# Adding up both far tiles on TensorE, and moving the second norm ahead of the gate products, in an attention and expert layer on 8 cores

## The chip, the cores and the metric

The kernel runs on the 8 cores of one Trainium2 chip, each core on its own 256 of 2048 tokens. The metric is the device time of the slowest core in microseconds, as the median of several runs. Each core has TensorE (PE; its weight loads are shown as PEld), VectorE (DVE), ScalarE (ACT), GpSimd (POOL), and SyncE (SP), which here only issues DMAs.

## The reference

The input is normed once. Of the normed rows `xn` an attention block and a mixture of experts are computed, and both are added to the input (cut to what matters):

```python
xn = layernorm(x)
# attention block on xn
h = ln(xn) * ln1_g + ln1_b
q, k, v, gate = h @ qkv_w + qkv_b, sigmoid(h @ gate_w + gate_b)      # 16 heads of 8
OFFSETS = 0..32, 48, 64, 96, 128, 192          # each row attends to rows at these distances behind it
alpha = softmax(q . shift(k, delta) / sqrt(8) + pos_bias)            # over the 38 offsets
out = sum over delta of alpha * shift(v, delta)
x1 = xn + (out * gate) @ out_w + out_b
ffn = gelu(ln(x1) @ fc1_w + fc1_b) @ fc2_w + fc2_b
attn = x1 + ffn
# experts on xn: 8 experts, the best 2 of a row by the router's softmax weigh in
g, u = min(gu[:128], 7), clip(gu[128:], -7, 7)                       # gu = xn @ gate_up[e] + bias
down = ((u + 1) * g * sigmoid(1.702 * g)) @ down_proj[e] + down_bias[e]
y = x + attn + sum over e of w[e] * down
```

## The kernel before

Each engine has one queue of instructions, written out by hand, and starts them in that order; semaphores (`S["..."]`) tie the engines together. All data is float32. A core's 256 own tokens are two tiles `t` of 128.

The offsets 0 to 32 ("near") go over TensorE in banded blocks: `near_max`, `near_shift`, an exponential on ScalarE, `near_transpose` on VectorE, `near_values` on TensorE. The four banks of these (b = 0 to 3) are interleaved with other work. The five offsets 48 to 192 ("far") are done with elementwise products: GpSimd's `far_scores(t)` (L294) multiplies queries with shifted keys, VectorE's `far_score_sum(t)` (L628) adds the 8 products of a head, L637 takes the maximum, and L642 joins it with the near maximum, which TensorE's `maxima_to_tokens` has brought into token order. That step needs `nmask_done` from GpSimd (L322). L643 and L645 form the exponents (`expo_sh`), ScalarE takes the exponentials (L455, L456), and then the weights times the values are formed: `far_values`, on VectorE for the first three offsets of tile 0 and all five of tile 1 (L650), on GpSimd for the last two of tile 0 (L304).

The five products of an offset must be added. For tile 0 TensorE does it: `far_sum` (L839) runs five matmuls of an identity with the products into one bank of PSUM (each float32 matmul shows as two instructions in the trace). For tile 1 VectorE does it in one `tensor_reduce` (L663). L666 and L669 add the two to the near part, L672 and L675 divide by the sum of the weights, TensorE transposes `o` (L912), and L682 adds the value bias and multiplies by the gate: that is `mix_t`, the mix. TensorE projects it with `outw` (L920) into `B_ATTN`, and once more into the sum of the experts (L923). L690 adds the residual (`x1`), L694 and L697 take its mean and variance (`stats2`), ScalarE the root (L465, `sd2_done`), VectorE the reciprocal (L702) and the normed rows `z2` (L706); TensorE transposes them (L929), and `h2_t` is made in two halves, by VectorE (L710) and by ScalarE (L469). Then come `fc1` (L937), the Gelu (L473), `fc2` (L946) and the result (L722).

An expert `e` has five steps. TensorE: `experts_in(e)` (L823), gate and up half. ScalarE: `up_out(e)` (L424) and `glu_out(e)` (L418). `clip(e)` clips the up half, on GpSimd (L330) for e under `POOL_CLIPS`, else on VectorE (L578). VectorE: `times_gate(e)` (L588). GpSimd: `times_weight(e)` (L312). TensorE: `experts_out(e)` (L836), which adds to the bank `B_ACC`.

ScalarE's functions need tables. Its queue ends, in this order, with

```python
                for e in range(3, EXPERTS):
                    up_out(e)
                    glu_out(e)
                A.activation(scratch[:, 3:4], warm[:, 0:1], ACT.Sqrt)

                act.wait_ge(S["stats2"], 1)
                A.activation(sd[:, 0, 0:OWN_TILES], mv[:, 0:OWN_TILES, 1], ACT.Sqrt, bias=EPS
                             ).then_inc(S["sd2_done"], 1)
                A.activation(scratch[:, 2:3], warm[:, 0:1], ACT.Gelu)
```

and the two activations on `scratch` are there to load the root's and the Gelu's table. `B_GU` is five banks of PSUM, so `experts_in(5)` to `(7)` wait until ScalarE has read experts 0 to 2.

Of the kernel before, what the change touches and what calls it, by code (L numbers as in the profile page):

```python
# [34 lines left out]
POOL_CLIPS = 2  # L35
# [27 lines left out]
def build(nc, x_own, x_halo, xt, first_consts, w_first, w_gate, late_consts, router, gate_up, down, down_bias, fc1, fc2, out_w, out, w_rows):  # L63
# [3 lines left out]
    with ExitStack() as ctx:  # L67
# [67 lines left out]
        ofar = sb("ofar", [128, HEADS, HN])  # L135
# [38 lines left out]
        FAR_SUM = bank(B_NTOK, 64, 64 + HEADS * HN)  # L174
# [7 lines left out]
                 "far_exp far_pv far_pv_pool ofar_done far_sum_ps near_part o_add linv_done o_ps o_done o_tr mix_done attn_ps x1_read stats2 sd2_done rs2_done z2_done z2_tr h2_a "  # L182
# [4 lines left out]
        with nc.Block() as block:  # L187
# [44 lines left out]
            def _(pool):  # L232
# [69 lines left out]
                def far_values():  # L302
                    pool.wait_ge(S["far_exp"], 1)
                    P.tensor_tensor(heads_prod[:, 0, 3:5],  # L304
                                    prod[:, 0, 3:5, :, HD].unsqueeze(3).to_broadcast([128, 2, HEADS, HD]),
                                    kvf[:, 5:7, 1, :].rearrange("p f (h d) -> p f h d", d=HD), ALU.mult
                                    ).then_inc(S["far_pv_pool"], 1)
# [171 lines left out]
            def _(dve):  # L479
# [154 lines left out]
                near_transpose(3)  # L634
# [11 lines left out]
                clip(2)  # L646
# [8 lines left out]
                far_values(0, 3)  # L655
                far_values(1, NFAR)
# [14 lines left out]
                dve.wait_ge(S["o_add"], 2)  # L671
# [12 lines left out]
                clip(4)  # L684
                times_gate(2)
                times_gate(3)
                times_gate(4)
# [343 lines left out]
```

## Time and profile before

| | |
|---|---|
| median of 3 runs | 46.29 us (46.22, 46.29, 47.65) |
| the profiled execution | 46.09 us, span of its slowest core (core 4) 44.2 us, 1.9 us around it |
| spans of the 8 cores | 43.7 to 44.2 us |
| granted TensorE clock | 1.000 of full speed on seven cores, 0.996 on one |
| busy: PE, PEld | 36.7 us (83% of the span), 26.3 us (60%) |
| busy: DVE, ACT, POOL | 32.5 us (74%), 28.4 us (64%), 23.0 us (52%) |

The span runs from the first to the last instruction of a core; the time of the execution is the larger number. Busy time says only how much work an engine has; what it waits for is read from the rows with start times.

### The profile page before, as it was taken

How to read it: one execution, taken by the hardware profiler on the slowest of the kernel's cores; microseconds unless marked ns; L12 is line 12 of the kernel's file. 1: busy time of each engine (PE TensorE's matmuls, PEld its weight loads, DVE VectorE, ACT ScalarE, POOL GpSimd, SP SyncE). 2: the span in 40 equal slices, each digit the busy share in tenths (PEclk: the TensorE clock that was granted, in tenths of full speed). 3: DMA queues.
4: the chain of work that ended last, by engine and by line, in shares of the span. 5: the costliest groups of instructions: out<-in, count | busy, mean ns of one | idle time of the engine just before them, and what ended most of it. 6: DMA issues, size and time to landing. Idle time of an engine off the chain costs nothing.

```text
span 44.2 us, 1055 instructions; the slowest of 8 cores (43.7 to 44.2 us)
## 1 busy us (share of the span) xinstructions
PE 36.7 (83%) x370; PEld 26.3 (60%) x370; DVE 32.5 (74%) x88; ACT 28.4 (64%) x67; POOL 23.0 (52%) x43
## 2 busy tenths in 40 slices
PE   0999589999996999499999959979988828999800
PEld 0323046788884868099698449837953224889600
DVE  2003995799979799999689699999999998304310
ACT  0940339799599579999930999993991864690000
POOL 5700429975008899899997440007799266500000
PEclk9999999999999999999999999999999999999999
DMA  0399279898829996698314995740000000000021
GB/s 0 55 331 242 52 214 242 161 188 239 348 101 209 260 250 117 145 278 209 125 51 159 282 297 161 104 145 30 9 0 0 0 0 0 7 15 0 0 70 49
DMA packets 3622, 5.69 MB, mean 129 GB/s; under 512 B 528, under 2 KB 2592, under 8 KB 3616
## 3 DMA queue, kind: packets, MB, share of 16 engines
q1 hardware_dynamic: 3328, 5.42, 48.4%
q10 hardware_dynamic: 288, 0.20, 1.5%
q8 instruction: 3, 0.05, 0.7%
q14 instruction: 3, 0.02, 0.3%
HBM read 4.55 MB, written 0.14 MB: 106 GB/s over the span
## 4 chain that ended last, share of the span: by engine, by line
DVE 40%; PE 21%; ACT 14%; issue 8%; DMA 7%; POOL 4%; POOLq 0%; DVEq 0%
DMA xo<-in_x_own 7%; PE ps L937 4%; PE ps L946 4%; ACT vbd L432 4%; ACT prob L411 4%; DVE th L588 3%; DVE prod L650 3%; PE ps L836 3%; DVE kvf L551 2%; ACT prob L402 2%; DVE kbd L545 2%; PE ps L744 2%; DVE z L706 2%; DVE sfar L631 2%; PE ps L823 2%
## 5 line engine op out<-in xcount | busy, mean ns | idle before, releaser
L312 POOL TENSOR_TENSOR act_w<-th,w_rep 128x256 f32<-128x256 f32 x8 | 6.2, 786 | 6.6 <-DVE th L588 6.6
L823 PE MATMUL ps<-xn_t,gu 128*128 128x256 f32 x32 | 8.0, 389 | 0.0
L823 PEld LDWEIGHTS ps<-xn_t,gu 128*128 128x128 f32 x32 | 5.7, 189 | 0.7
L731 PE MATMUL ps<-warm 128*128 128x512 bf16 x12 | 4.5, 536 | 1.2 <-DVE warm L491 1.2
L836 PE MATMUL ps<-act_w,down_sb 128*128 128x256 f32 x16 | 4.7, 399 | 0.3 <-POOL act_w L312 0.2
L787 PE MATMUL ps<-kbd,qm 128*128 128x256 f32 x16 | 3.9, 388 | 0.4 <-ACT ps L357 0.4
L588 DVE SCALAR_TENSOR_TENSOR th<-th,up 128x256 f32<-128x256 f32 x8 | 4.1, 546 | 0.1
L424 ACT ACTIVATE up<-ps,up_bias 128x256 f32<-128x256 f32 x8 | 3.7, 482 | 0.8 <-PE ps L823 0.8
L418 ACT ACTIVATE th<-ps,wa 128x256 f32<-128x256 f32 x8 | 3.7, 494 | 0.0
L836 PEld LDWEIGHTS ps<-act_w,down_sb 128*128 128x128 f32 x16 | 2.7, 189 | 1.7 <-POOL act_w L312 1.5
L731 PEld LDWEIGHTS ps<-warm 128*128 128x128 bf16 x12 | 1.5, 132 | 3.4 <-issue 1.6
L787 PEld LDWEIGHTS ps<-kbd,qm 128*128 128x128 f32 x16 | 2.9, 189 | 1.0 <-ACT qm L386 0.6
L298 POOL TENSOR_TENSOR prod<-q_tok,kvf 128x640 f32<-128x640 f32 x2 | 3.1, 1550 | 0.2 <-DMA kvf<-kvf 0.2
L573 DVE STREAM_TRANSPOSE prob_t<-prob 128x512 f32<-128x512 f32 x4 | 2.8, 694 | 0.4 <-ACT prob L411 0.4
L874 PE MATMUL ps<-vbd,prob_t 128*32 128x36 f32 x128 | 2.3, 200 | 0.7 <-ACT vbd L432 0.7
L874 PEld LDWEIGHTS ps<-vbd,prob_t 128*32 128x32 f32 x128 | 2.0, 112 | 1.3 <-ACT vbd L432 1.0
L562 DVE TENSOR_REDUCE nmax<-ps 128x8 f32<-128x512 f32 x4 | 2.7, 669 | 0.0
L503 DVE BATCH_NORM_STATS2 stats<-xo 128x6 f32<-128x128 f32 x2 | 0.5, 286 | 2.9 <-DMA xo<-in_x_own 2.9
L402 ACT ACTIVATE prob<-prob 128x512 f32<-128x512 f32 x3 | 1.9, 631 | 0.8 <-DVE prob L567 0.7
L473 ACT ACTIVATE hid<-ps,wa 128x256 f32<-128x256 f32 x4 | 1.8, 473 | 0.8 <-PE ps L937 0.8
L357 ACT COPY ps<-ca 128x512 f32<-128x512 f32 x4 | 2.2, 594 | 0.0
L330 POOL TENSOR_SCALAR up<-up 128x256 f32<-128x256 f32 x2 | 2.1, 1066 | 0.2
(137 smaller groups left out, 84.3 us busy)
## 6 DMA issues: line engine op xcount, KB each, us to landing
gu<-in_gate_up SPq DMA_DIRECT2D x2, 512.0 KB, 9.0
w_rep<-w_rows SPq DMA_DIRECT2D x2, 512.0 KB, 5.9
kvf<-kvf SPq DMA_DIRECT2D x3, 192.0 KB, 3.0
down_sb<-in_down SPq DMA_DIRECT2D x1, 512.0 KB, 7.0
fc_sb<-in_fc SPq DMA_DIRECT2D x2, 256.0 KB, 6.6
ca<-in_first_consts SPq DMA_DIRECT2D x1, 256.0 KB, 6.0
wa<-in_w_first SPq DMA_DIRECT2D x1, 211.0 KB, 3.5
cl<-in_late_consts SPq DMA_DIRECT2D x1, 196.0 KB, 6.9
```

The costliest lines, as they stand in the source:

```text
L298: P.tensor_tensor(heads_prod[:, t], q_tok[:, t, :].rearrange("p (h d) -> p h d", d=HD).unsqueeze(1).to_broadcast([128, NFAR, HEADS, HD]), ...
L312: P.tensor_tensor(act_w[:, e, :], th[:, e, :], w_rep[:, e, :], ALU.mult).then_inc(S["act_done"], 1)
L402: A.activation(prob[:, b, :], prob[:, b, :], ACT.Exp).then_inc(S["near_exp"], 1)
L418: A.activation(th[:, e, :], bank(B_GU[e % len(B_GU)], 0, OWN), ACT.Gelu_apprx_sigmoid, bias=col(C_GU + 2 * e)).then_inc(S["th_done"], 1)
L424: A.activation(up[:, e, :], bank(B_GU[e % len(B_GU)], OWN, 2 * OWN), ACT.Identity, bias=up_bias[:, e:e + 1]).then_inc(S["u_done"], 1)
L573: V.transpose(prob_t[:, SC_BLOCKS * b:SC_BLOCKS * b + SC_BLOCKS].rearrange("p s g w -> p (s g w)"), prob[:, b, :]).then_inc(S["probt_done" ...
L588: V.scalar_tensor_tensor(out=th[:, e, :], in0=th[:, e, :], scalar=TOP, in1=up[:, e, :], op0=ALU.min, op1=ALU.mult).then_inc(S["gu_act"], 1)
L731: last = E.matmul(bank(b), warm[:, 0:128], warm[:], start=True, stop=True, skip_group_check=True)
L787: last = E.matmul(sc[b][:, i].rearrange("p g w -> p (g w)"), qm[:, s].rearrange("p j r -> p (j r)"), kbd[:, :, BLOCK * s:BLOCK * s + WINDO ...
L823: last = E.matmul(bank(B_GU[e % len(B_GU)], OWN * half, OWN * half + OWN), gu[:, e, INNER * half:INNER * half + INNER], xn_t[:], start=Tru ...
L836: return E.matmul(bank(B_ACC, 0, OWN), down_sb[:, e, :], act_w[:, e, :], start=False, stop=(e == EXPERTS - 1), skip_group_check=True)
L874: last = E.matmul(O_NEAR[32 * g:32 * g + 32, t, VB * hg:VB * hg + VB], prob_t[:, s, hg, BLOCK * half:BLOCK * half + BLOCK], vbd[:, s + hal ...
```

## The change

TensorE adds up both far tiles: `far_sum(t)` is called twice, ten matmuls in all, `ofar` and the reduce are gone, and one addition over both tiles takes the place of two. `far_values` is shared out anew: VectorE takes offsets 0 to 3 of tile 0 and 0 to 2 of tile 1, GpSimd the other three. GpSimd does `far_scores(1)` before the mask of the maxima, and clips four experts in place of two, the last three of them behind its far values. On VectorE `near_transpose(3)` moves behind `expo_sh`, and `clip(2)` to `clip(4)` and `times_gate(2)` to `(4)` leave the stretch between there and `x1`. `x1` and the second norm stand directly behind the mix, the gate products 2 and later behind them. On TensorE `maxima_to_tokens` goes ahead of `near_values(3)`, `experts_in(6)` and `(7)` move back, and `experts_out(3)` to `(7)` come later, four of them behind `fc1`. No line of ScalarE's queue is changed.

```diff
-POOL_CLIPS = 2
+POOL_CLIPS = 4
...
-        FAR_SUM = bank(B_NTOK, 64, 64 + HEADS * HN)
+        FAR_SUM = bank(B_NTOK, 64, 64 + OWN_TILES * HEADS * HN)
...
+                far_scores(1)
                 pool.wait_ge(S["near_max"], SC_BANKS)
...
-                far_scores(1)
-
-                for e in range(POOL_CLIPS):
+
+                def clip(e):
...
-                pool.wait_ge(S["sfar_done"], 1)
-                far_values()
+
+                clip(0)
+                far_values(0, 4)
+                far_values(1, 3)
+                for e in range(1, POOL_CLIPS):
+                    clip(e)
...
                 far_score_sum(0)
-                near_transpose(3)
                 far_score_sum(1)
...
-                clip(2)
+                near_transpose(3)
                 dve.wait_ge(S["far_exp"], 1)
...
-                far_values(0, 3)
-                far_values(1, NFAR)
+                far_values(0, 4)
+                far_values(1, 3)
...
-                dve.wait_ge(S["far_pv"], 2)
-                V.tensor_reduce(ofar[:], prod[:, 1].rearrange("p f h n -> p h n f"), AX.X, ALU.add).then_inc(S["ofar_done"], 1)
                 dve.wait_ge(S["near_part"], 1)
-                dve.wait_ge(S["far_sum_ps"], 1)
-                V.tensor_tensor(o_sum[:, 0], o_sum[:, 0], FAR_SUM.rearrange("p (h n) -> p h n", n=HN), ALU.add
+                dve.wait_ge(S["far_sum_ps"], OWN_TILES)
+                V.tensor_tensor(o_sum[:], o_sum[:], FAR_SUM.rearrange("p (t h n) -> p t h n", t=OWN_TILES, n=HN), ALU.add
                                 ).then_inc(S["o_add"], 1)
-                dve.wait_ge(S["ofar_done"], 1)
-                V.tensor_tensor(o_sum[:, 1], o_sum[:, 1], ofar[:], ALU.add).then_inc(S["o_add"], 1)
-                clip(3)
...
-                def far_sum():
+                def far_sum(t):
 
                     pe.wait_ge(S["expo_sh"], 1)
-                    pe.wait_ge(S["far_pv"], 1)
-                    pe.wait_ge(S["far_pv_pool"], 1)
+                    pe.wait_ge(S["far_pv"], t + 1)
+                    pe.wait_ge(S["far_pv_pool"], t + 1)
+                    w = HEADS * HN
                     for f in range(NFAR):
-                        last = E.matmul(FAR_SUM, ident, prod[:, 0, f].rearrange("p h n -> p (h n)"), start=(f == 0),
-                                        stop=(f == NFAR - 1), skip_group_check=True)
+                        last = E.matmul(FAR_SUM[:, w * t:w * t + w], ident, prod[:, t, f].rearrange("p h n -> p (h n)"),
+                                        start=(t == 0 and f == 0), stop=(f == NFAR - 1), skip_group_check=True)
                     last.then_inc(S["far_sum_ps"], 1)
```

The order of TensorE's queue from the last near bank to the transposes of `o`. A row gives the line, the operation, output and inputs, and how many follow each other. Before:

```order
L874 MATMUL ps<-vbd,prob_t 32x36 x32
L861 MATMUL ps<-nmax_m,cl 32x16 x8
L823 MATMUL ps<-xn_t,gu 128x256 x4
L832 MATMUL ps<-w_t,db 128x256
L845 MATMUL ps<-prod,xo 128x144 x5
L823 MATMUL ps<-xn_t,gu 128x256 x4
L912 MATMUL ps<-xo,o 128x128 x2
```

The same place of TensorE's queue in the changed kernel, where lines are numbered anew (`experts_in` is L821, the near values L873, the far sums L844):

```order
L873 MATMUL ps<-vbd,prob_t 32x36 x16
L860 MATMUL ps<-nmax_m,cl 32x16 x8
L821 MATMUL ps<-xn_t,gu 128x256 x2
L873 MATMUL ps<-vbd,prob_t 32x36 x16
L821 MATMUL ps<-xn_t,gu 128x256 x2
L830 MATMUL ps<-w_t,db 128x256
L844 MATMUL ps<-prod,xo 128x144 x10
L821 MATMUL ps<-xn_t,gu 128x256 x2
L911 MATMUL ps<-xo,o 128x128 x2
```

`near_values(3)` now stands between experts 3 and 4, ten far matmuls stand where five stood, and only `experts_in(5)` is left ahead of the transposes. The rest of TensorE's queue, before:

```order
L823 MATMUL ps<-xn_t,gu 128x256 x2
L920 MATMUL ps<-outw,mix_t 128x128 x2
L923 MATMUL ps<-mix_t,outw 128x256
L836 MATMUL ps<-act_w,down_sb 128x256 x5
L929 MATMUL ps<-xo,z2 128x128 x2
L836 MATMUL ps<-act_w,down_sb 128x256
L937 MATMUL ps<-h2_t,fc1_sb 128x256 x4
L836 MATMUL ps<-act_w,down_sb 128x256 x2
L946 MATMUL ps<-hid,fc2_sb 128x128 x8
```

And the rest of TensorE's queue in the changed kernel, where the experts' outputs are L834:

```order
L821 MATMUL ps<-xn_t,gu 128x256 x2
L917 MATMUL ps<-outw,mix_t 128x128 x2
L920 MATMUL ps<-mix_t,outw 128x256
L821 MATMUL ps<-xn_t,gu 128x256 x2
L834 MATMUL ps<-act_w,down_sb 128x256 x3
L929 MATMUL ps<-xo,z2 128x128 x2
L834 MATMUL ps<-act_w,down_sb 128x256
L937 MATMUL ps<-h2_t,fc1_sb 128x256 x4
L834 MATMUL ps<-act_w,down_sb 128x256 x4
L946 MATMUL ps<-hid,fc2_sb 128x128 x8
```

`experts_in(6)` stands where `experts_in(7)` stood, `experts_in(7)` follows behind the projections, and four outputs in place of two stand between `fc1` and `fc2`. VectorE's queue from the residual to the last gate product, before:

```order
L690 TENSOR_TENSOR x1<-ps,xn_b 128x256
L694 BN_STATS stats<-x1 128x6 x2
L697 BN_AGGR mv<-stats 128x2 x2
L578 TENSOR_SCALAR up<-up 128x256 x2
L702 RECIPROCAL rs<-sd 128x2
L588 SCALAR_TENSOR_TENSOR th<-th,up 128x256
L706 TENSOR_SCALAR z2<-x1,mv,rs 128x128 x2
L588 SCALAR_TENSOR_TENSOR th<-th,up 128x256
L710 TENSOR_SCALAR h2_t<-ps,wa 128x128
L578 TENSOR_SCALAR up<-up 128x256
L588 SCALAR_TENSOR_TENSOR th<-th,up 128x256
```

VectorE's queue in the changed kernel, from the mix to the first of the three pairs of clip (L582) and gate product (L592) that end it:

```order
L680 SCALAR_TENSOR_TENSOR mix_t<-ps,wa,gate_t 128x256
L684 TENSOR_TENSOR x1<-ps,xn_b 128x256
L688 BN_STATS stats<-x1 128x6 x2
L691 BN_AGGR mv<-stats 128x2 x2
L592 SCALAR_TENSOR_TENSOR th<-th,up 128x256
L582 TENSOR_SCALAR up<-up 128x256
L592 SCALAR_TENSOR_TENSOR th<-th,up 128x256
L697 RECIPROCAL rs<-sd 128x2
L700 TENSOR_SCALAR z2<-x1,mv,rs 128x128 x2
L592 SCALAR_TENSOR_TENSOR th<-th,up 128x256
L704 TENSOR_SCALAR h2_t<-ps,wa 128x128
L582 TENSOR_SCALAR up<-up 128x256
```

Two gate products and a clip stand between the statistics and the reciprocal, and from `z2` on four gate products and three clips are still to come, where two products and one clip were.

## Rows read from the trace of the kernel before

**Rows 1.** The chain that ended last, core 4: start us, duration us, what.

```profile
37.23 1.96 PE ps L937 x8
39.20 0.86 PE ps L836 x4
```

**Rows 2.** VectorE in order of time, core 4: start us, duration us, instruction, idle before.

```profile
21.43 0.71 DVE L573 STREAM_TRANSPOSE prob_t<-prob 128x512 f32<-128x512 f32 x1 [0.44 <-ACT prob L411]
22.25 0.90 DVE L631 TENSOR_REDUCE sfar<-prod 128x80 f32<-128x720 f32 x1
...
24.22 0.29 DVE L578 TENSOR_SCALAR up<-up 128x256 f32<-128x256 f32 x1
...
26.55 0.44 DVE L659 TENSOR_TENSOR o_sum<-ps,expo 128x288 f32<-128x288 f32 x1
26.92 1.39 DVE L663 TENSOR_REDUCE ofar<-prod 128x144 f32<-128x720 f32 x1
...
28.86 0.35 DVE L672 RECIPROCAL linv<-o_sum 128x32 f32<-128x32 f32 x1
29.24 0.49 DVE L675 TENSOR_TENSOR o<-o_sum,linv 128x128 f32<-128x128 f32 x2
...
33.13 0.41 DVE L690 TENSOR_TENSOR x<-ps,xn_b 128x256 f32<-128x256 f32 x1
```

**Rows 3.** TensorE in order of time, core 4, same columns.

```profile
21.82 1.04 PE L874 MATMUL ps<-vbd,prob_t 128*32 128x36 f32 x58
...
23.00 2.00 PE L823 MATMUL ps<-xn_t,gu 128*128 128x256 f32 x8
24.92 0.69 PE L832 MATMUL ps<-w_t,db 8*128 8x256 f32 x2
26.09 1.46 PE L845 MATMUL ps<-prod,xo 128*128 128x144 f32 x10 [0.48 <-POOL prod L304]
...
29.96 1.04 PE L823 MATMUL ps<-xn_t,gu 128*128 128x256 f32 x4
30.86 0.71 PE L920 MATMUL ps<-outw,mix_t 128*128 128x128 f32 x4
31.41 0.60 PE L923 MATMUL ps<-mix_t,outw 128*128 128x256 f32 x2
```

**Rows 4.** ScalarE in order of time, core 4, same columns.

```profile
24.34 0.49 ACT L455 ACTIVATE prod<-expo 128x160 f32<-128x160 f32 x1 [1.88 <-DVE expo L645]
...
31.03 0.47 ACT L424 ACTIVATE up<-ps,up_bias 128x256 f32<-128x256 f32 x1 [0.75 <-PE ps L823]
...
31.89 1.28 ACT L462 ACT_TABLE_LOAD   x1
...
34.38 0.20 ACT L465 ACTIVATE sd<-mv 128x2 f32<-128x2 f32 x1 [0.99 <-DVE mv L697]
34.60 1.28 ACT L467 ACT_TABLE_LOAD   x1
...
36.67 0.46 ACT L469 ACTIVATE h_t<-ps,wa 128x128 f32<-128x128 f32 x1 [0.58 <-PE ps L929]
```

**Rows 5.** GpSimd in order of time, core 4, same columns.

```profile
20.19 1.54 POOL L298 TENSOR_TENSOR prod<-q_tok,kvf 128x640 f32<-128x640 f32 x1
21.84 2.21 POOL L330 TENSOR_SCALAR up<-up 128x256 f32<-128x256 f32 x2
...
35.30 0.76 POOL L312 TENSOR_TENSOR act_w<-th,w_rep 128x256 f32<-128x256 f32 x1 [0.82 <-DVE th L588]
...
38.04 0.73 POOL L312 TENSOR_TENSOR act_w<-th,w_rep 128x256 f32<-128x256 f32 x1 [0.76 <-DVE th L588]
```

**Rows 6.** VectorE in order of time, gate products of experts 5 and 6.

```profile
34.82 0.40 DVE L588 SCALAR_TENSOR_TENSOR th<-th,up 128x256 f32<-128x256 f32 x1
...
36.06 0.41 DVE L588 SCALAR_TENSOR_TENSOR th<-th,up 128x256 f32<-128x256 f32 x1
```

**Rows 7.** All instructions of line 706, nanoseconds shortest/median/longest.

```profile
L706 DVE TENSOR_SCALAR z<-x,mv,rs x2: 333/538/742, 35.1 to 35.4; 128x128 f32<-128x128 f32 x2
```

More of the change, by code:

```diff
@@ L134, in build @@
         linv = sb("linv", [128, OWN_TILES, HEADS])
-        ofar = sb("ofar", [128, HEADS, HN])
         o_sum = sb("o_sum", [128, OWN_TILES, HEADS, HN])
@@ L181, in build @@
                  "near_exp nmask_done probt_done v_ps v_done far_ps far_ev far_shift far_bias far_prod sfar_sum sfar_done ntok_ps expo_sh expo_done "
-                 "far_exp far_pv far_pv_pool ofar_done far_sum_ps near_part o_add linv_done o_ps o_done o_tr mix_done attn_ps x1_read stats2 sd2_done rs2_done z2_done z2_tr h2_a "
+                 "far_exp far_pv far_pv_pool far_sum_ps near_part o_add linv_done o_ps o_done o_tr mix_done attn_ps x1_read stats2 sd2_done rs2_done z2_done z2_tr h2_a "
                  "h2_b fc1_ps hid_done fc2_ps outs_ps sum_done y_done w_tr wt_done w_stored wrep_in0 wrep_in1 gu_ps u_done th_done "
@@ L300, in far_scores, with far_values @@
                             "p f (h d) -> p f h d", d=HD), ALU.mult).then_inc(S["far_prod"], 1)
-                def far_values():
+                def far_values(t, f):
                     pool.wait_ge(S["far_exp"], 1)
[L304 to L307, printed above, removed]
+                    P.tensor_tensor(heads_prod[:, t, f:NFAR],
+                                    prod[:, t, f:NFAR, :, HD].unsqueeze(3).to_broadcast([128, NFAR - f, HEADS, HD]),
+                                    kvf[:, 4 * t + 2 + f:4 * t + 2 + NFAR, 1, :].rearrange("p f (h d) -> p f h d", d=HD),
+                                    ALU.mult).then_inc(S["far_pv_pool"], 1)
                 def times_weight(e):
@@ L661, in _ @@
                                 ).then_inc(S["near_part"], 1)
[L662 to L663 removed]
                 dve.wait_ge(S["near_part"], 1)
[L665 to L666 removed]
+                dve.wait_ge(S["far_sum_ps"], OWN_TILES)
+                V.tensor_tensor(o_sum[:], o_sum[:], FAR_SUM.rearrange("p (t h n) -> p t h n", t=OWN_TILES, n=HN), ALU.add
                                 ).then_inc(S["o_add"], 1)
[L668 to L671 removed]
+                dve.wait_ge(S["o_add"], 1)
                 V.reciprocal(linv[:], o_sum[:, :, :, HD]).then_inc(S["linv_done"], 1)
@@ L683, in _ @@
                                        op1=ALU.mult).then_inc(S["mix_done"], 1)
[L684 to L687, printed above, removed]
                 dve.wait_ge(S["xnb_done"], 1)
@@ L698, in _ @@
                 last.then_inc(S["stats2"], 1)
-                clip(5)
-                clip(6)
+                times_gate(2)
+                clip(4)
+                times_gate(3)
                 dve.wait_ge(S["sd2_done"], 1)
                 V.reciprocal(rs[:, 0, 0:OWN_TILES], sd[:, 0, 0:OWN_TILES]).then_inc(S["rs2_done"], 1)
-                times_gate(5)
                 dve.wait_ge(S["rs2_done"], 1)
@@ L707, in _ @@
                                     ).then_inc(S["z2_done"], 1)
-                times_gate(6)
+                times_gate(4)
                 dve.wait_ge(S["z2_tr"], 1)
@@ L711, in _ @@
                                 ).then_inc(S["h2_a"], 1)
+                clip(5)
+                times_gate(5)
+                clip(6)
+                times_gate(6)
                 clip(7)
@@ L900, in _ @@
                 near_values(2)
-                near_values(3)
                 maxima_to_tokens()
                 experts_in(3)
+                near_values(3)
                 experts_in(4)
                 open_sum()
-                far_sum()
+                far_sum(0)
+                far_sum(1)
                 experts_in(5)
-                experts_in(6)
                 for n, t in enumerate((1, 0)):
@@ L913, in _ @@
                 last.then_inc(S["o_tr"], 1)
-                experts_in(7)
+                experts_in(6)
                 pe.wait_ge(S["mix_done"], 1)
                 pe.wait_ge(S["outw_in"], 16)
-                pe.wait_ge(S["u_done"], 5)
-                pe.wait_ge(S["th_done"], 5)
                 for t in range(OWN_TILES):
@@ L923, in _ @@
                 E.matmul(bank(B_ACC, 0, OWN), outw[:], mix_t[:], start=False, stop=False, skip_group_check=True)
-                for e in range(5):
+                experts_in(7)
+                for e in range(3):
                     experts_out(e)
+                pe.wait_ge(S["u_done"], 5)
+                pe.wait_ge(S["th_done"], 5)
                 pe.wait_ge(S["z2_done"], OWN_TILES)
@@ L929, in _ @@
                     E.transpose(bank(B_Z2[t], 0, 128), z2[:, t, :], ident).then_inc(S["z2_tr"], 1)
-                experts_out(5)
+                experts_out(3)
                 pe.wait_ge(S["h2_a"], 1)
@@ L938, in _ @@
                              start=True, stop=True).then_inc(S["fc1_ps"], 1)
-                for e in range(6, EXPERTS):
+                for e in range(4, EXPERTS):
                     last = experts_out(e)
```

## The prediction

> **What bounds the kernel now.** I read the chain of waits first, from its end. It ends in TensorE's queue: `fc1` at 37.23, two experts' outputs at 39.20, and `fc2` behind them at 40.06 (39.20 + 0.86) [rows 1]. So the end is set by when `fc1` starts and by what stands between `fc1` and `fc2`. In front of `fc1` VectorE is the bound: in its order of time, from 22.25 to the gate product at 36.06, almost no row has idle time before it, and the residual starts at 33.13 only because a clip and three gate products stand between it and the mix [rows 2, 6]. TensorE had the projection running from 30.86 [rows 3]: 1.5 us of VectorE's queue lie between its end at 31.57 and `x1`. ScalarE waits 0.99 us for `stats2` with the root's table already loaded, and the Gelu's table is loaded before `h_t` is due (34.60 + 1.28, against 36.67) [rows 4]. Both table loads are hidden, by VectorE's lateness.
>
> All times below are on the clock of the profiled execution: 46.09 us, of which 44.2 are span; it lies 0.2 us under the median of 46.29.
>
> **Part 1, up to the exponentials: a gain of 0.9.** With `far_scores(1)` first, GpSimd starts it where the mask started and ends it at about 21.4 instead of 21.73 (20.19 + 1.54) [rows 5]. VectorE's second score sum no longer stands behind `near_transpose(3)` (21.43 + 0.71), so it starts at about 21.4 and not 22.25 [rows 2]. The near maxima must be there by 22.75: on TensorE 64 near matmuls took 0.9 us from 21.82, so one bank is 0.45, and the maxima 0.3 behind it, in time [rows 3]. The exponentials start at 23.46 and not 24.34 [rows 4]: -0.88. The moved transpose then runs 23.35 to 24.06, beside the exponential, at no cost on VectorE.
>
> **Part 2, the far sums: a loss that eats it.** TensorE now sets the pace. Experts 3 and 4 took 1.92 us for eight instructions (23.00 to 24.92), 0.96 each [rows 3]. Expert 3 ends at about 23.7; `near_values(3)` waits for the transpose until 24.08 and takes 0.47; expert 4 ends at 25.5; the first matmul of the experts' sum took from 24.92 to 25.61, say 0.55 where it follows directly: 26.05. Ten far instructions started 0.13 us apart, (1.46 - 0.29)/9 [rows 3], so twenty last 19 x 0.13 + 0.29 = 2.8: far sums done at 28.87. The values are not late for it: VectorE and GpSimd form them from 24.05 on, 128 + 256 elements at GpSimd and 512 + 384 at VectorE, done by about 26.1 even if the two engines take turns.
>
> VectorE then does one addition of 288 elements from PSUM, priced like L659 at 0.44, and the reciprocal at 0.35, each with 0.02 to wait for the one before: `o` starts at 29.7 and not 29.24 [rows 2]: +0.5. What was removed (the reduce of 1.39, the second addition, two clips) [rows 2] doesn't show, because VectorE stands idle from about 26 to 28.87. The three clips that GpSimd now has, at 1.1 each [rows 5], run from 26.2 to 29.4, under this idle time; were that cover gone, gate product 2 would wait for them.
>
> **Part 3, the residual: a gain of 1.0.** The two gate products ahead of the mix stay, and an expert's input stands ahead of the projection as before. So mix and projection shift by 0.5: L920 at 31.36, done at 32.07 [rows 3]. `x1` starts at 32.1 and not 33.13, and `stats2` is there at 33.3 where it was at 34.34.
>
> **Part 4, the root: a loss of 1.3.** The change calls ScalarE's root and its table kept, and indeed its queue is untouched: the root still stands behind `glu_out(7)` and a table load. But `experts_in(7)` has moved behind the projections. Its place: projection 31.36, the second projection at 31.91 (0.55 later, as 30.86 to 31.41), expert 7 at 32.35, done at 33.4, 1.04 as L823 at 29.96 [rows 3]. ScalarE then repeats what it did from 31.03: up, Gelu of the gate and table load take 31.03 to 33.17, 2.14 us, and the two small activations 0.3 [rows 4]. So the table is there at 35.55, the root runs from 35.66 to 35.86 instead of from 34.38, and the Gelu's table load ends at 37.16. `stats2`, ready at 33.3, waits 2.3 us. Queued behind the root on ScalarE are the Gelu's table and the second half of `h2_t`; behind `sd2_done` on VectorE the reciprocal, `z2`, and four gate products. VectorE's work ahead of that wait (two products, one clip) is done by about 34.9, so it idles for a microsecond.
>
> Both table loads are now on the path at 1.28 each [rows 4]. In the Trainium skill, the page "ScalarE: Activation LUTs" (section What ACT_TABLE_LOAD costs) gives the same 1283 ns but adds a drain of some 1380 ns to each switch. By that the two loads would cost 2.8 us more; here the up half, the Gelu and the start of the load lie within 0.86 us (31.03 to 31.89), and the Gelu's load starts 0.02 us behind the end of the root (34.58, 34.60), so I don't add it.
>
> **Part 5, up to fc1: +0.6 against before.** Reciprocal at 35.9, then `z2`. One of its halves took 742 ns beside a product on GpSimd, the other 333 [rows 7]; now GpSimd has nothing to do, since its products 0 to 3 are over by 35.7, and both end by 36.65. Transposed by 37.1. The other half of `h2_t` waits for the Gelu's table, 37.27 to 37.73; before, 36.67 to 37.13. `fc1` starts at 37.83 and not 37.23: +0.6. VectorE's half, behind gate product 4, ends at 37.6 and is hidden.
>
> **Part 6, outputs 4 to 7 last: another 0.9 at least, 1.7 likely.** Two experts' outputs took 0.86 behind `fc1`'s end [rows 1]; they now start at 39.8, and four take 1.73: `fc2` at 41.5 and not at 40.06, +1.5. That is the floor, if `act_w` 7 is there by 41.1. From 36.62 four gate products, three clips and `h2_t` are to come, and every one feeds a product of GpSimd. If the two engines didn't disturb each other, a pair of clip (0.29) and product (0.40) is 0.7 on VectorE [rows 2, 6], and the last `act_w` is ready at 40.5: in time. But the trace shows them taking turns: product 5 on VectorE ran from 34.82, GpSimd's from 35.30 to 36.06, and VectorE's product 6 began at 36.06, with the second half of `z2` at 742 ns held in between [rows 5 to 7]. Experts 5, 6 and 7 took from 34.82 to 38.77, 1.32 us each [rows 5, 6]. Some of that is `z2` and `h2_t`; priced by turns alone (0.40 + 0.73 + 0.15 for a clip) it is 1.28. From 36.62 four experts are then ready at 41.7 to 41.9. Output 7 follows in 0.45: `fc2` at 42.3, +2.25.
>
> In the Trainium skill, "SBUF — State Buffer" (Who interferes with whom) has the rule behind this: the port pair that VectorE and GpSimd share is an exclusive lock, taken by a VectorE operation with two inputs in SBUF or in a two-port mode, and the later one blocks until the other is done. The longest half of `z2` agrees. By the rule the end is +2.25, without it +1.5, and it speaks against stacking four gate products and four weight products at the end.
>
> **The sum**, read at the points of the path: the exponentials 0.9 early, `o` 0.5 late, `x1` 1.0 early, the root 1.3 late, `fc1` 0.6 late, `fc2` 1.5 to 2.25 late. Behind `fc2` nothing changes. I take 2.25, since the pace of 1.32 is of the very instructions that remain: 46.09 + 2.25 = 48.34, and 0.1 more towards the median gives 48.4. The bounds: 46.09 + 1.5 = 47.6, and 46.09 + 2.9 = 49.0, if TensorE stalls for another 0.3 at the far sums, as it did ahead of the experts' sum, and the pace is 1.4.
>
> **Rivals.**
> The turns don't count: VectorE gets ahead of GpSimd while outputs 4 to 6 keep TensorE busy. Then the floor of part 6 holds: 47.6. For it: clips are short and can slip into gaps. Against: the pace of experts 5 to 7.
>
> The root isn't late: if ScalarE had finished expert 7 when `stats2` arrives at 33.3, `z2` would end at 34.2 and `fc1` start near 35.3, and the end would be set by the turns alone: 34.2 + 5.1 = 39.3 for `act_w` 7, `fc2` at 39.8, 45.9 us, no change. Against: the order of both queues, and expert 7's 1.04 us cannot start before the projections.
>
> Faster, the other side: the same early root, and the last products undisturbed. Then TensorE's own work decides: `fc1` 35.3 to 37.1, four outputs to 38.8, `fc2` 1.1 us earlier than now, 45.0 us. It needs the root before 34.0; from a root later than that the four outputs behind `fc1` take the gain back.
>
> A worse one: TensorE waits 1.7 us for `z2`. Its granted clock is 1.000 of 2.4 GHz throughout now. If it fell to the lower level in that gap, `fc1`, the outputs and `fc2` (2.0 us for `fc1` [rows 1], 1.7 for four outputs, about as much for `fc2`) would double: some 53 us; I give it 0.02. Or a stall at a far sum and a clip on GpSimd that holds up `o` by one 1.1: 49.3.
>
> **Chances.** Forecast 0.57; turns don't count 0.20; root not late, no change 0.08; faster 0.04; worse 0.11. Two per cent is about what can be told from no change here, 45.4 and 47.2. Slower than 47.2 are the forecast, most of the second, and the worse case: 0.86; within 0.10; faster 0.04. The range leaves out the two early-root cases and the far end of the worst: 47.2 to 49.1.
>
> **What the profile after would show.** The exponentials of L455 at about 23.5; twenty far matmuls ending near 28.9, with VectorE idle for 2 to 3 us before its addition; `x1` near 32.1; ScalarE busy with expert 7 when `stats2` comes, the root near 35.7 and both table loads in the chain; `fc1` near 37.8; VectorE's last products and GpSimd's alternating, and TensorE waiting for `act_w` ahead of `fc2`. I am wrong if the root runs before 34.5, or if the last `act_w` is ready before `fc1` ends.

## Result and profile after

The changed kernel takes **49.84 us** (median of 4 runs, 49.59 to 50.22); the kernel before takes 46.36 us beside it (46.22 to 47.65). The ratio is **1.0744, 95% interval 1.0679 to 1.0808**: 3.5 us slower. The forecast was 48.4 with a range up to 49.1. The direction was right, the size too small by 1.4 us. Medians are over all executions, but the ratios and the counts of cores below leave out those in which one die was over 1% longer than the other at a lower clock, or which lay over 1.5% above the fastest of their kernel; with them 13 of 32 cores of the changed kernel had a fallen clock, and 5 of 304 of the kernel before, four of these in one slow die.

The profiled execution took 49.84 us, 48.0 of them span. Core by core (span, mean granted TensorE clock):

```profile
core 4: 46.8 us, clock 1.000
core 5: 47.3 us, clock 0.964
core 6: 48.0 us, clock 0.964
core 7: 47.8 us, clock 1.000
```

Core 4 is the one whose rows stand ahead of the prediction, and its input arrived at 3.98 us in both traces, so its points can be compared directly:

| core 4, start | before | after | shift | predicted |
|---|---|---|---|---|
| exponentials | 24.34 | 23.54 | -0.80 | -0.88 |
| `o` | 29.24 | 30.21 | +0.97 | +0.5 |
| `x1` | 33.13 | 32.65 | -0.48 | -1.0 |
| root | 34.38 | 36.13 | +1.75 | +1.3 |
| `fc1` | 37.23 | 38.31 | +1.08 | +0.6 |
| last `act_w` ready | 38.77 | 41.95 | +3.18 | +3.0 |
| `fc2` | 39.90 | 42.54 | +2.64 | +2.25 |

Core 4 alone would give 46.8 + 1.84 = 48.6 us. The granted clock fell on cores 1, 2, 3, 5 and 6. But core 7, at full clock, ended only 0.2 us ahead of the slowest: its exponentials started at 24.46, 0.92 behind those of core 4. So in this one execution the clock sets only the last 0.2 us. This is the chain of the slowest, core 6 (start, duration, what):

```profile
27.09 2.66 PE ps L844 x20
...
35.24 1.28 ACT L466
36.53 0.20 ACT scratch L466
36.74 0.10 ACT sd L469
36.86 0.17 DVE rs L697
...
37.81 0.61 PE ps L929 x2
38.42 0.85 PE ps L834 x2
39.28 2.83 PE ps L937 x8
42.10 1.73 PE ps L834 x8
43.83 1.80 PE ps L946 x16
```

`fc1` takes 2.83 us here against 1.96 in [rows 1]. The far sums, expert 7 ahead of the root, the root's table and TensorE's last outputs make up the chain; the VectorE work that bounded the kernel before is gone from it.

TensorE of core 4 in order of time (what stands in brackets is idle time and what ended it), answering to [rows 3]:

```profile
24.18 0.71 PE L873 MATMUL ps<-vbd,prob_t 128*32 128x36 f32 x32 [0.41 <-DVE prob_t L577]
24.83 1.13 PE L821 MATMUL ps<-xn_t,gu 128*128 128x256 f32 x4
25.89 0.69 PE L830 MATMUL ps<-w_t,db 8*128 8x256 f32 x2
26.51 2.72 PE L844 MATMUL ps<-prod,xo 128*128 128x144 f32 x20
...
37.30 0.41 PE L929 MATMUL ps<-xo,z 128*128 128x128 f32 x2 [1.56 <-DVE z L700]
...
38.31 1.97 PE L937 MATMUL ps<-h_t,fc_sb 128*128 128x256 f32 x8 [0.16 <-issue]
40.11 1.51 PE L834 MATMUL ps<-act_w,down_sb 128*128 128x256 f32 x6
42.01 0.70 PE L834 MATMUL ps<-act_w,down_sb 128*128 128x256 f32 x2 [0.38 <-POOL act_w L312]
```

The far sums ended at 29.23 and `fc2` waited for GpSimd's last product. VectorE and ScalarE of core 4 around the root, answering to [rows 2] and [rows 4]:

```profile
29.34 0.46 DVE L667 TENSOR_TENSOR o_sum<-o_sum,ps 128x288 f32<-128x288 f32 x1 [3.52 <-PE ps L844]
...
33.63 0.25 DVE L691 BATCH_NORM_AGGREGATE mv<-stats 128x2 f32<-128x6 f32 x2
...
36.35 0.17 DVE L697 RECIPROCAL rs<-sd 128x2 f32<-128x2 f32 x1 [1.09 <-ACT sd L469]
36.55 0.60 DVE L700 TENSOR_SCALAR z<-x,mv,rs 128x128 f32<-128x128 f32 x2
```

```profile
33.87 0.47 ACT L428 ACTIVATE up<-ps,up_bias 128x256 f32<-128x256 f32 x1 [1.03 <-PE ps L821]
34.25 0.47 ACT L422 ACTIVATE th<-ps,wa 128x256 f32<-128x256 f32 x1
34.73 1.28 ACT L466 ACT_TABLE_LOAD   x1
36.02 0.20 ACT L466 ACTIVATE scratch<-warm 128x1 f32<-128x1 bf16 x1
36.13 0.19 ACT L469 ACTIVATE sd<-mv 128x2 f32<-128x2 f32 x1
36.34 1.28 ACT L471 ACT_TABLE_LOAD   x1
```

The statistics were there at 33.88 (33.63 + 0.25) and the root ran 2.25 us later: ScalarE was still at expert 7, whose matmuls now run behind the projections.

### The profile page after: what moved, and what is told of

The parts are those of the page before. It is cut to its first block, busy times and chain, and to the rows that moved or that the text cites. A ratio compares the mean times of both kernels' runs of the same rounds, so it can differ in the third digit from the quotient of the medians.

```text
span 48.0 us, 1074 instructions; the slowest of 8 cores (46.2 to 48.0 us)
## 1 busy us (share of the span) xinstructions
PE 40.1 (83%) x380; PEld 29.2 (61%) x380; DVE 30.2 (63%) x84; ACT 28.6 (59%) x67; POOL 25.7 (53%) x46
## 4 chain that ended last, share of the span: by engine, by line
PE 47%; DVE 22%; ACT 10%; DMA 7%; issue 4%; POOL 4%; DVEq 0%; POOLq 0%
PE ps L821 10%; DMA xo<-in_x_own 7%; PE ps L937 6%; PE ps L844 6%; PE ps L873 5%; PE ps L834 5%; PE ps L946 4%; ACT vbd L436 3%; ACT L466 3%; DVE kvf L555 2%; DVE kbd L549 2%; PE ps L742 2%; PE ps L756 2%; PE ps L729 2%; DVE qm L541 2%
## 5 line engine op out<-in xcount | busy, mean ns | idle before, releaser
L821 PE MATMUL ps<-xn_t,gu 128*128 128x256 f32 x32 | 8.5, 392 | 0.0
L729 PE MATMUL ps<-warm 128*128 128x512 bf16 x12 | 5.4, 622 | 1.2 <-DVE warm L495 1.2
L821 PEld LDWEIGHTS ps<-xn_t,gu 128*128 128x128 f32 x32 | 5.6, 189 | 0.7
L834 PE MATMUL ps<-act_w,down_sb 128*128 128x256 f32 x16 | 4.7, 418 | 0.3 <-POOL act_w L312 0.3
L592 DVE SCALAR_TENSOR_TENSOR th<-th,up 128x256 f32<-128x256 f32 x8 | 4.5, 574 | 0.3
L330 POOL TENSOR_SCALAR up<-up 128x256 f32<-128x256 f32 x4 | 4.3, 1063 | 0.5 <-ACT up L428 0.2
L834 PEld LDWEIGHTS ps<-act_w,down_sb 128*128 128x128 f32 x16 | 3.1, 208 | 1.1 <-POOL act_w L312 0.7
L873 PEld LDWEIGHTS ps<-vbd,prob_t 128*32 128x32 f32 x128 | 2.3, 112 | 2.1 <-ACT vbd L436 1.0
L873 PE MATMUL ps<-vbd,prob_t 128*32 128x36 f32 x128 | 2.7, 200 | 1.1 <-ACT vbd L436 0.7
L937 PE MATMUL ps<-h_t,fc_sb 128*128 128x256 f32 x8 | 3.0, 546 | 0.0
L937 PEld LDWEIGHTS ps<-h_t,fc_sb 128*128 128x128 f32 x8 | 2.2, 295 | 0.9 <-DVE h_t L704 0.4
L844 PE MATMUL ps<-prod,xo 128*128 128x144 f32 x20 | 2.7, 291 | 0.0
L844 PEld LDWEIGHTS ps<-prod,xo 128*128 128x128 f32 x20 | 2.5, 190 | 0.3 <-issue 0.3
```

Source lines behind the costliest of these rows:

```text
L592: V.scalar_tensor_tensor(out=th[:, e, :], in0=th[:, e, :], scalar=TOP, in1=up[:, e, :], op0=ALU.min, op1=ALU.mult).then_inc(S["gu_act"], 1)
L729: last = E.matmul(bank(b), warm[:, 0:128], warm[:], start=True, stop=True, skip_group_check=True)
L821: last = E.matmul(bank(B_GU[e % len(B_GU)], OWN * half, OWN * half + OWN), gu[:, e, INNER * half:INNER * half + INNER], xn_t[:], start=Tru ...
L834: return E.matmul(bank(B_ACC, 0, OWN), down_sb[:, e, :], act_w[:, e, :], start=False, stop=(e == EXPERTS - 1), skip_group_check=True)
L844: last = E.matmul(FAR_SUM[:, w * t:w * t + w], ident, prod[:, t, f].rearrange("p h n -> p (h n)"), start=(t == 0 and f == 0), stop=(f == N ...
L873: last = E.matmul(O_NEAR[32 * g:32 * g + 32, t, VB * hg:VB * hg + VB], prob_t[:, s, hg, BLOCK * half:BLOCK * half + BLOCK], vbd[:, s + hal ...
```

## Experiments

Distances between two points of one core, such as from the exponentials to `o`, don't depend on when a core's input came, so most verdicts rest on them. "Fallen" cores have a mean granted clock under 0.97, "held" ones the rest. For the changed kernel held cores have a median span of 46.6 us, and **9 of 24 were fallen**, two at least in every execution. For the kernel before the held median is 44.0, with 0 of 224 fallen over all its groups of runs.

**Where the far sums' delay comes from.** Tile 1 goes back to VectorE:

```diff
+V.tensor_reduce(ofar[:], prod[:, 1].rearrange("p f h n -> p h n f"), AX.X, ALU.add)
...
 far_sum(0)
-far_sum(1)
```

> The changed kernel with one part undone: the far values of tile 1 are again added by VectorE's reduce (1.39 us), TensorE sums tile 0 alone. Theory A (the twenty matmuls on TensorE are what made `o` late): `far_sum(1)`, 1.3 us of TensorE, is gone, VectorE fills its idle 3.5 us with the reduce, `o` starts near 28.3 instead of 30.2, and everything behind it, the root too, comes 1.7 us sooner: cores whose clock holds end near 45.1 instead of 46.8, 48.1 us in all. Rival B (the late root alone sets the end, whatever `o` does): under 0.3 us.

Measured: 48.99 us (48.89 to 49.07), ratio 1.0631 (1.0502 to 1.0759); 11 of 16 fallen. From the exponentials to `o` it took 5.51 us and not 6.67, and `fc2` came earlier by the same 1.16. It gave back less than expected, since one sum already comes late on TensorE. VectorE of core 7:

```profile
25.70 1.40 DVE L668 TENSOR_REDUCE ofar<-prod 128x144 f32<-128x720 f32 x1 [0.27 <-POOL prod L305]
27.72 0.30 DVE L671 TENSOR_TENSOR o_sum<-o_sum,ps 128x144 f32<-128x144 f32 x1 [0.62 <-PE ps L850]
```

VectorE waits 0.62 for TensorE's sum of tile 0, although ten matmul instructions fewer stand in TensorE's queue. So part of the loss is TensorE's queue ahead of the sums. That part is moved next: the experts' bias sum goes behind the far sums.

```diff
-open_sum()
 far_sum(0)
 far_sum(1)
+open_sum()
```

> The changed kernel with the far sums ahead of the experts' bias sum on TensorE (one matmul pair, 0.62 us). Theory A (TensorE's queue ahead of the far sums sets when `o` starts): far sums 0.6 us sooner, `o` 6.05 us behind the exponentials instead of 6.67, 0.6 us off the whole, 49.3 us. Rival B (the far values on VectorE and GpSimd are what the sums wait for, they end 2.45 us behind the exponentials): under 0.2 us.

Measured: 49.05 us (48.80 to 52.66, 5 runs), ratio 1.0545 (1.0463 to 1.0627); exponentials to `o` 5.85, so -0.8; held cores 46.0. One exchanged line is worth two thirds of what the VectorE reduce gave. TensorE of core 4:

```profile
26.17 2.61 PE L844 MATMUL ps<-prod,xo 128*128 128x144 f32 x20
28.71 0.69 PE L830 MATMUL ps<-w_t,db 8*128 8x256 f32 x2
```

**The early part alone, in the kernel before.** The far sum stays as it was; only GpSimd's order, `near_transpose(3)` and `near_values(3)` move.

```diff
 far_scores(0)
+far_scores(1)
...
-near_transpose(3)
 far_score_sum(1)
```

> The kernel before with part 1 alone: both far scores first on GpSimd, near_transpose(3) behind the exponents, the maxima ahead of near_values(3). Theory A (VectorE's queue is the path from the far scores to the residual, so what it gains ahead is kept): exponentials 0.8 us sooner, everything behind them 0.4 to 0.8 sooner, 45.7 us. Rival B (the gain is lost where GpSimd's mask or the near values now come late): 46.3 us or more.

Measured: 46.62 us (10 runs), ratio 1.0017 (0.9964 to 1.0070): nothing. The exponentials came 0.4 to 0.6 earlier and `o` took 5.6 us behind them instead of 4.9. On VectorE of core 4 the reduce was followed by a wait for TensorE that the kernel before didn't have:

```profile
28.70 0.30 DVE L666 TENSOR_TENSOR o_sum<-o_sum,ps 128x144 f32<-128x144 f32 x1 [0.43 <-PE ps L845]
```

**The later part alone, in the kernel before.** Mix, norm, gate products, expert 7 and outputs as in the change; the far sums as before.

```diff
-clip(4)
-times_gate(2)
-times_gate(3)
-times_gate(4)
...
+experts_in(7)
-for e in range(5):
+for e in range(3):
     experts_out(e)
```

> The kernel before with the later part of the change alone: norm directly behind the mix, expert 7 behind the projections, gate products and outputs moved back; tile 1 still summed on VectorE. Theory A (the move costs by itself: root late, products and outputs stacked at the end): x1 1.4 us sooner, root 0.8 us later, fc2 1.7 us later, 48.0 us and more where the clock falls. Rival B (only the late far sums made the move bad): 46.3 us or less.

Measured: 49.56 us (49.04 to 50.78). Held cores 45.65, that is +1.65; 6 of 8 fallen. Its root waited for the table as in the change (core 4):

```profile
33.80 1.28 ACT L462 ACT_TABLE_LOAD   x1
35.09 0.20 ACT L462 ACTIVATE scratch<-warm 128x1 f32<-128x1 bf16 x1
35.20 0.19 ACT L465 ACTIVATE sd<-mv 128x2 f32<-128x2 f32 x1
```

So on held cores the later part costs 1.65, and the early part and the far sums together another 0.95 (46.6 - 45.65). The fallen clock belongs to the later part: it comes without the far sums too.

**Expert 7 ahead of the projections.**

```diff
 experts_in(6)
+experts_in(7)
 pe.wait_ge(S["mix_done"], 1)
...
-experts_in(7)
```

> The changed kernel with experts_in(7) ahead of the projections again, behind experts_in(6). Theory A (ScalarE's queue is what makes the root late: the root stands behind expert 7's two activations and a table load): x1 comes 0.9 us later (33.5), but the root 1.0 us sooner (35.1 instead of 36.1), fc1 1.0 us sooner, 48.9 us. Rival B (the path runs through x1 and the statistics, not through ScalarE): 0.9 us slower, 50.7 us.

Measured: 49.86 us (49.44 to 51.75), ratio 1.0786 (1.0587 to 1.0985); 5 of 16 fallen, held cores 46.6. The root came 11.59 us behind the exponentials and not 12.59: one microsecond earlier, so it was expert 7 that held it. But `fc2` gained only 0.36 and the time nothing. `z2` now meets a product of GpSimd (core 0, VectorE, then GpSimd):

```profile
36.04 1.24 DVE L700 TENSOR_SCALAR z<-x,mv,rs 128x128 f32<-128x128 f32 x2
```

```profile
35.48 1.72 POOL L312 TENSOR_TENSOR act_w<-th,w_rep 128x256 f32<-128x256 f32 x2 [2.34 <-DVE th L592]
```

It took 1.24 instead of 0.60, and the four experts behind it are unchanged (4.79 from the end of `z2` to the last `act_w`).

**The turns of VectorE and GpSimd.** GpSimd doesn't multiply experts 5 to 7 by the router's weights; their outputs read the gate product itself. This leaves part of the computation out.

```diff
-for e in range(EXPERTS):
+for e in range(5):
     times_weight(e)
```

> The changed kernel without GpSimd's products of experts 5 to 7: TensorE takes these experts' gate products unweighted, so the router's weights of three experts are left out of the result. Theory A (VectorE and GpSimd take turns): VectorE's last gate products take 0.42 us and not 0.78, they end at about 39.8 instead of 41.1, and fc2 starts 0.6 us sooner, held only by the four outputs. Rival B (VectorE is slow there for another reason): 0.78 us as before, and only the last product of GpSimd (0.7 us) is saved.

Measured: 50.06 us (49.64 to 50.66), ratio 1.0770 (1.0656 to 1.0883); 4 of 16 fallen. Held cores 46.1, from the exponentials to `fc2` 18.3 and not 19.0. The last two gate products, in the change (core 4) and here (core 4):

```profile
39.28 0.78 DVE L592 SCALAR_TENSOR_TENSOR th<-th,up 128x256 f32<-128x256 f32 x1
...
40.37 0.78 DVE L592 SCALAR_TENSOR_TENSOR th<-th,up 128x256 f32<-128x256 f32 x1
```

```profile
39.44 0.42 DVE L592 SCALAR_TENSOR_TENSOR th<-th,up 128x256 f32<-128x256 f32 x1
...
40.18 0.42 DVE L592 SCALAR_TENSOR_TENSOR th<-th,up 128x256 f32<-128x256 f32 x1
```

The same instruction takes 0.42 alone and 0.78 beside GpSimd, and a step of the pattern 0.74 instead of 1.09. The time hardly followed the held cores (-0.5): the slowest core is a fallen one, where TensorE and not GpSimd is late.

**Gate products 0 to 2 in VectorE's idle stretch**, the others one place earlier, three outputs behind `fc1`.

```diff
+times_gate(0)
+times_gate(1)
+times_gate(2)
 dve.wait_ge(S["near_part"], 1)
 dve.wait_ge(S["far_sum_ps"], OWN_TILES)
```

> The changed kernel with gate products 0 to 2 in VectorE's idle stretch ahead of the far sums, every later product one place earlier, and three outputs behind fc1 instead of four. Theory A (the end is set by the products that are left behind z2, VectorE and GpSimd taking turns at 1.09 us each, and by the number of outputs behind fc1): fc1 0.2 us sooner, the last product of GpSimd 1.1 us sooner, fc2 1.2 us sooner, 48.6 us. Rival B (only fc1's start counts): 0.2 us, 49.6 us.

Measured: 50.34 us (50.06 to 51.32); 5 of 16 fallen, held cores 46.3. From the end of `z2` to the last `act_w` it took 3.71 instead of 4.79, one turn less, as expected. But half of that was lost in front: GpSimd's products started early and `o`, whose two inputs lie in SBUF, took 1.02 instead of 0.49 (core 0):

```profile
30.50 1.02 DVE L676 TENSOR_TENSOR o<-o_sum,linv 128x128 f32<-128x128 f32 x2
```

From the exponentials to `fc2` it took 18.37 and not 19.00, but the time shows nothing of it. In the profiled execution cores 2 and 6 ended last, at 48.8 and 48.4 us, with `fc2` in step with the other held cores: it was their last transfer of the result that landed late (core 2: KB, us from issue to landing; 1.5 us on core 4). What delayed it isn't known.

```profile
y<-y_t SPq DMA_DIRECT2D x1, 64.0 KB, 3.3
```

**The clock.** First the changed kernel once more, unaltered.

> The changed kernel itself, unaltered, so that the other kernels of this group have it on the same chip. Expected: 49.8 us, about a third to a half of the cores with a fallen clock (0.964), none of them over the wait for z2 in the kernel before.

Measured: 50.24 us (49.85 to 50.30), **8 of 16 fallen**; over all runs fallen cores have a median span of 47.7, held ones 46.7. Then the gap ahead of `z2`'s transposes is filled on TensorE with six matmuls of zeros, written to a bank that has been read already:

```diff
 pe.wait_ge(S["th_done"], 5)
+zeros(6)
 pe.wait_ge(S["z2_done"], OWN_TILES)
```

> The changed kernel with six matmuls of zeros (1.3 us, into a bank that is read already) between the experts' outputs 0 to 2 and the wait for z2. Theory A (the granted clock falls because TensorE stands idle for 1.6 us there): no core's clock falls, the cores that ended at 47.3 to 48.0 end at 46.2 to 47.0, 1 us less in all, 48.8 us. Rival B (the clock falls from the work of the whole kernel, or by chance): the same cores' times, 49.8 us or more.

Measured: 49.29 us (48.99 to 49.70), ratio 1.0695 (1.0564 to 1.0826), **0 of 32 fallen**. Windows of 2 us (length; busy time and instructions of PE, PEld, DVE, ACT, POOL; granted clock; DMA share; GB/s) of core 6 of the change, which fell, and core 0 of this kernel:

```profile
36.00:38.00 2.00, 0.44 (x3) 0.22 (x2) 1.10 (x4) 1.97 (x4) 0.58 (x1) 0.97 0.00 0
38.00:40.00 2.00, 2.00 (x6) 1.39 (x6) 1.54 (x5) 0.79 (x3) 1.17 (x2) 0.50 0.00 0
40.00:42.00 2.00, 2.00 (x8) 1.65 (x7) 1.55 (x3) 1.24 (x3) 1.28 (x3) 0.68 0.02 4
```

```profile
36.00:38.00 2.00, 1.95 (x10) 1.03 (x11) 1.12 (x5) 1.97 (x4) 0.41 (x2) 1.00 0.00 0
38.00:40.00 2.00, 1.80 (x9) 1.30 (x8) 1.79 (x5) 1.18 (x5) 1.24 (x2) 1.00 0.00 0
```

The added matmuls have no other use, and yet the kernel is 0.55 to 0.95 us faster than the two groups of the change. The three groups weren't run side by side, and the ratios to the kernel before, 1.0695 here and 1.0744 for the change, have intervals that overlap, so the gain in time is less certain than the count of cores. On all eight cores of its trace the way from the exponentials to `fc2` takes 19.00, as on the held cores of the change: the fill cost nothing there.

> The changed kernel with two repairs at once: tile 1 reduced on VectorE, and six matmuls of zeros in the wait for z2. Theory A (the two causes are apart and add up: 1.1 us for the far sums on every core, 1.0 us for the fallen clock on the slowest): no clock falls, all cores end near 45.6, 48.0 us. Rival B (the clock falls in another gap instead, or zeros delay the transposes): 48.9 us.

This kernel joins the VectorE reduce of tile 1 and the fill. Measured: 48.41 us (48.07 to 49.12), ratio 1.0421 (1.0342 to 1.0499), 0 of 24 fallen, held 45.8. So the two repairs add: 0.6 from the fill (48.99 to 48.41) and 0.9 from the reduce (49.29 to 48.41). What remains against the kernel before, 2.0 us, is mostly the later part (+1.65 on held cores).

**What can be kept.** The kernel before with two more clips on GpSimd:

```diff
-POOL_CLIPS = 2
+POOL_CLIPS = 4
```

> The kernel before with experts 2 and 3 clipped on GpSimd, behind its far values, and nothing else. Theory A (VectorE's queue is the path and the clip of expert 3 stands in it): 0.2 us sooner at `o` and at the end, 46.1 us. Rival B (a GpSimd clip of 1.1 us holds up VectorE's additions through the port they share): no gain, 46.3 us or more.

Measured: 46.69 us (10 runs), ratio 1.0027 (0.9981 to 1.0072): no gain. Exponentials to `o` 4.83 against 4.90. Then the early part, these clips, the far sum ahead of the bias sum, and expert 6 behind `o`'s transposes, where expert 7 stands already, everything later as before:

```diff
 near_values(2)
-near_values(3)
 maxima_to_tokens()
 experts_in(3)
+near_values(3)
 experts_in(4)
-open_sum()
 far_sum()
+open_sum()
...
-experts_in(6)
```

> The kernel before with part 1 (early exponentials), both clips on GpSimd, the far sum of tile 0 ahead of the experts' bias sum, and experts 6 and 7 behind the transposes of `o`. Theory A (part 1 alone gained nothing because TensorE's queue made the far sum 1 us late and the transposes wait for experts 5 and 6): `o` 0.6 us sooner, 45.8 us. Rival B (the end is set by VectorE and GpSimd taking turns from the first gate product, and by the root behind expert 7): 46.3 us.

Measured: **46.11 us** (45.55 to 46.48, 6 runs), ratio **0.9869 (0.9801 to 0.9938)**, a small gain on the kernel before (46.41 beside it), about 1%; 0 of 24 fallen, held cores 43.55 against 44.0. Core 4, TensorE and VectorE:

```profile
26.45 1.39 PE L848 MATMUL ps<-prod,xo 128*128 128x144 f32 x10
27.77 0.69 PE L835 MATMUL ps<-w_t,db 8*128 8x256 f32 x2
```

```profile
26.78 1.39 DVE L667 TENSOR_REDUCE ofar<-prod 128x144 f32<-128x720 f32 x1
28.09 0.29 DVE L670 TENSOR_TENSOR o_sum<-o_sum,ps 128x144 f32<-128x144 f32 x1
```

TensorE's sum ends at 27.84 and VectorE's reduce at 28.17, and VectorE waits for neither: here the earlier exponentials arrive at `o` (4.83 behind them), which they did neither in the change nor alone. Of the four things changed at once, the clips alone gained nothing; the others weren't tried one by one.

## Why the prediction was wrong, point by point

**What failed: the clock, in "A worse one", and a sum without a term for the slowest of eight cores.** The prediction named the mechanism, the 1.7 us wait for `z2` (1.56 measured), and gave it 0.02 and a price of "some 53 us", noting that the granted clock was 1.000 throughout before. Neither number held. The clock fell on 9 of 24 and 8 of 16 cores, at least two in every execution of eight, and on such a core it cost 0.6 to 1.0 us, not five (19.6 to 20.0 us from the exponentials to `fc2` on fallen cores, 19.0 on held ones). On core 6 `fc1` took 3.04 instead of 1.97:

```profile
39.07 3.04 PE L937 MATMUL ps<-h_t,fc_sb 128*128 128x256 f32 x8
```

Then the clock came back, and part of the delay was absorbed, since the outputs behind `fc1` wait for GpSimd on a held core too (0.38 on core 4). That the fall hangs on the wait is shown by the fill: 0 of 56 cores in its two kernels. A rare accident was priced where the question was a cost of about one microsecond, at a place where one core of eight is enough.

In the time of the slowest core the fallen clock is worth about half a microsecond, not all that was missed: the fill gave back 0.55, and without their fallen cores the eight executions of the two groups of the change would have ended 0 to 1.2 us earlier, 0.4 on average. With the fill the kernel still takes 49.29, over the forecast's 49.1. The rest is in the next two points.

**What was mis-sized: part 2, `o` at +0.5.** It came at +0.97, and most of the difference reached `fc2` (+2.64 for +2.25). The far sums ended at 29.23 and not 28.87. Of the 0.36, the later transpose ahead of `near_values(3)` gave 0.10, `near_values(3)` itself 0.18 (0.65 instead of 0.47), expert 4 some 0.11 and the bias sum 0.07, while the twenty far instructions took 0.08 less than their 2.8. The addition followed 0.11 behind the sums, where the forecast had it directly behind. The error is that TensorE's instructions ahead of the sums were priced by their pace in the middle of longer rows (64 near matmuls in 0.9, eight of the experts in 1.92) or by a guess ("say 0.55"), where the first of them starts behind a wait. The two experiments on this stretch return 1.16 and 0.82 us; the bias sum alone, one line away, was worth more than the whole predicted loss of 0.5.

**Together:** held cores +2.6 (44.0 to 46.6) where the sum had 2.25, and the slowest core of an execution, half a microsecond over the held median before, now 1.4 over it: 46.36 + 2.6 + 0.9 = 49.9. About half of the 0.9 is the clock, by the figures above. For the rest the held cores themselves lie further apart: in the eight executions the slowest of them ended at 47.1 to 48.5 us, as core 7 did, against 44.1 to 44.9 in the counted ones of the kernel before. Why they spread more isn't shown.

**Part 1** was right in size (-0.80 for -0.88). Alone it is worth nothing, as part 2 said of this change: TensorE's sum sets `o` as soon as the exponentials are early.

**Part 3** gave -0.48 for -1.0, which is part 2's error; from `o` to `x1` it took 2.44, as forecast 2.4.

**Part 4** held. The root ran 2.25 us behind the statistics, with one table load in front of it and one behind it on the path, and moving expert 7 gave back 1.0. On the drain, the measured rows decide: 34.73 is the start of a load whose predecessor began at 34.25, and the root's successor load began 0.21 behind the root's start. Nothing like the 1380 ns that the Trainium skill, "ScalarE: Activation LUTs" (What ACT_TABLE_LOAD costs), adds to a switch shows up; the 1.28 us agrees with its 1283 ns. By the sum of that page the root would have come at 37.5, an estimate (36.13 + 1.38), and it came at 36.13. What part 4 didn't say is that an earlier root is worth only a third of itself, 0.36 of 1.0, because `z2` then meets GpSimd.

**Part 5** held relative to the root: from root to `fc1` 2.18, forecast 2.17.

**Part 6** held in its mechanism. From the end of `z2` to the last `act_w` it took 4.80 us on core 4 (37.15 to 41.95), forecast 5.15 (36.65 to 41.8), and TensorE waited 0.38 for it. The pace was over-priced, 1.28 to 1.32 us an expert where the last three came 1.09 apart. The cause is the turn-taking: without GpSimd's product the VectorE product took 0.42 and not 0.78. This agrees with the exclusive lock in the Trainium skill, "SBUF — State Buffer" (Who interferes with whom), and so does `o` at 1.02 beside GpSimd's products.

**Rivals.** "The turns don't count" (0.20) and "the root isn't late" (0.08) fell on the same rows, and "faster" (0.04) with the second; neither of the two signs of being wrong appeared. The bounds of the sum, 47.6 to 49.0, held for what they covered, 48.6 for core 4.

**Still open.** Why one core's clock falls and another's doesn't. Cores 4 and 6 waited the same 1.56 us behind the same work, half a microsecond apart. Over the two traces of the changed kernel 9 of the 11 cores with a wait of 1.56 or 1.57 fell, and none of the 5 with 1.25; but with the VectorE reduce 5 of 6 cores with 1.25 fell, so the length of the last wait doesn't decide alone. Nor is it the place: with expert 7 ahead, cores 1 and 2 fell though the wait for `z2` had shrunk to 0.16; there TensorE had stood idle before, 1.52 us for a product of GpSimd. In the kernel before the wait was 0.97 us, and on the cores counted there the clock never fell:

```profile
36.20 0.44 PE L929 MATMUL ps<-xo,z 128*128 128x128 f32 x2 [0.97 <-DVE z L706]
```

What decides between these was not tried.

## What to carry to other kernels

When a change opens a wait on TensorE in a program on many cores, price the fall of its clock as a likely cost of limited size: with a chance of one in three for a core, hardly an execution on eight is without one. Ask how long the slow stretch can last, not whether everything behind doubles, and give the sum a term for how far the slowest core lies behind the one that was read. Two engines that end together were better here than moving all the work to the one that looked free: the split of the far sums between TensorE and VectorE, with TensorE's share ahead of the bias sum, was the only arrangement tried in which the earlier exponentials paid off. A queue that is full of independent work, experts' products here, should be looked through for what can stand behind the awaited instruction before anything is moved to another engine.

## What the runs showed of the hardware

- The granted clock went from 1.00 to 0.50 (1.2 of 2.4 GHz) on some cores behind idle waits of 1.25 to 1.57 us; on core 6 it was low from about 37.9 to 41.3 us, for an expert's output and most of `fc1`, and then back at 1.00. With the wait filled by matmuls it never fell (0 of 56 cores).
- It fell core by core, not die by die: cores 0, 4 and 7 held, 1, 2, 3, 5 and 6 fell in one execution.
- GpSimd's clip of 128 x 256 took 1.06 us where VectorE's took 0.29, and its product of two tensors of that size 0.73 where VectorE's gate product took 0.42.
- A VectorE product beside a GpSimd product took 0.78 instead of 0.42, the two small products of `o` 1.02 instead of 0.49, and both halves of `z2` 1.24 instead of 0.60.
